# New instruction orders, a payload moved to ScalarE and filler products ahead of a decoder block with routed experts

## The chip, the cores and the metric

The kernel runs on one core of one Trainium2 chip. The metric is the device time of one execution in microseconds (us). The kernel before was run three times: 194.97, 192.9 and 196.81 us, median 194.97 us.

## The reference

Shapes: x and context are (8, 128, 128) in float32, so 8 batches of 128 tokens with 128 features; 8 heads of 16; the mask is (8, 128, 128). Cut to what matters:

```python
x = x + attn_block(layernorm(x))          # below
x = x + xattn(layernorm(x), ctx, ctx, mask)
x = x + moe(layernorm(x), gate_w, w1, w2)

def attn_block(x):                         # 8 heads, HD = 16, NQ = 8
    Q, K, V = x @ Wq + bq, x @ Wk + bk, x @ Wv + bv        # per head
    qq, kq = Q @ Wc2q + bc2q, K @ Wc2q + bc2q
    fid = (qq @ kq.T) / max(|qq| |kq|, 1e-8)
    qw = fid * (1 + 0.1 * sin(pi * fid))
    cw = Q @ K.T / sqrt(HD)
    attn = softmax(0.5 * qw + 0.5 * cw) @ V @ Wo + bo
    x1 = layernorm(x + attn) * g1 + beta1
    qm = (x1 @ W1 + b1) @ Wm + bm
    qe = tanh(qm) * cos(qm * pi / 4)
    ff = (qe @ Wqo + bqo) @ W2 + b2
    return layernorm(x1 + ff) * g2 + beta2

def xattn(q, k, v, mask):
    logits = where(mask < -1, mask, q @ k.T / sqrt(128))
    return softmax(logits) @ v

def moe(tokens, gate_w, w1, w2):           # 1024 tokens, 16 experts, 80 places each
    logits = tokens @ gate_w.T
    e, weight = argmax(logits), max(softmax(logits))
    rank = place of the token among those of its expert; kept if rank < 80
    return weight * (gelu(tokens_of(e) @ w1[e]) @ w2[e]), 0 for tokens not kept
```

## The kernel before, in words

All of it is one program in which five engines each work through a list of instructions in order and wait on counters (semaphores) that the others raise. Apart from filler products and the scores of the maxima (bf16), the work is float32. The 8 batches are taken as 4 pairs (`NPAIR`); the 64 head and batch combinations as 16 groups of four (`GROUPS`), four groups to a pair.

**Prologue.** SyncE loads x in two halves, then the weights, the context, the mask and the experts' weights. VectorE clears tiles (L703 to L709, among them `va`, L705), takes the statistics of each x tile, and `normalise(h)` (L723) makes xn. TensorE makes a row of biases (L997), turns Wq and Wk (L1001, L1002), multiplies them by the block form of Wc2q (L1005), turns xn four tiles at a time (`turn4`, L991), lays the bias row into two banks (L1012, L1014: one row, 512 columns) and adds the products for the reduced queries and keys (L1021); then come q, k and v (L1029 to L1035) and the transposes of the weights that are folded together. GpSimd makes the constants, `onesb` (L330) among them, after it has made both halves' reciprocal deviations.

**Cosine loop.** For each group TensorE makes the cosines (`cosines`, L1070, products on 32 rows), ScalarE takes the sine (L550), VectorE makes the gain from it (`gain`, L765). Between them lie the folds of the weights (`fold_ps`, `fold_sb`: L1129 to L1150 on TensorE, L554 to L567 on ScalarE, L782 to L786 on VectorE), the smallest norms (`small_known`, L787 to L789), the bf16 products from which VectorE takes row maxima (`maxima`, L1108; `maximum`, L772), and the turning and centring of the context (`turn_ctx`, `centre_ctx` L1124; `ctx_copy` L545). At the end each engine branches over a guarded path that runs for tiny norms only.

**Pipeline over pairs.** `dots` makes the scores (L1199, L1204, on 32 rows), `arg` (L835) and `exponential` (L584) the softmax's numerators, `mix` (L1217) the mixed values, `divide` the quotient, `project_input` and `project` (L1252 to L1262) the output; then `squares_1`, `rstd_1`, `qm_of`, `tanh_of` and `cosine_of` (VectorE, 13 small instructions, each waiting for the one before), `feed`, `squares_2`, `rstd_2`, `gained_out`, `x2_of`; the cross attention `turn_x2`, `logits`, `logits_scaled` (L626), `masked_maxima`, `logits_exp`, `turn_weights`, `weights_copy`, `weigh` and `x3_of` (L907, L909); then the routing: `turn_x3`, `x3_copy`, `gate`, `route` (L920 to L926), `rank`, `slots_of` (L955 to L961), `counted`, `stats_4`, `rstd_4` (L404), `payload` (L933 to L938), `gate_exp` (L652) and `gate_weight` (L949). `scatter(p)` (L455) on GpSimd issues, for each of the two batches of a pair, an indirect DMA that writes the tokens' rows to `slot_tokens` in DRAM; it waits for the slots, the gate weight, the payload and `residual_copy` (L647). `stats_4` and `payload` read the third residual `xs`.

The order of all this is an explicit list of calls on each engine, written out by hand or by a search: it stands at the end of each engine's part. A call takes its place in its engine's list, whatever it waits for.

**Experts.** When all eight scatters have landed SyncE reads the tokens back by expert, in four quarters (L289). Between the last `rank` and that read TensorE runs 34 filler products of 128x512 bf16 whose result nobody reads (L1334). Then it turns the tokens (L1339), and runs 16 experts, the first product (L1351) of one beside the second (L1365) of the one two before; ScalarE applies gelu, VectorE (L980) weighs and adds the residual, GpSimd scatters to the output (L469).

`DVE_COSINES` says which pairs' `cosine_of` VectorE does: all four. GpSimd's function of the same name is never called.

## Time and profile before

| | us |
|---|---|
| median of three runs | 194.97 |
| the three runs | 194.97, 192.9, 196.81 |
| the profiled execution, own time | 194.41 |
| its span, first to last instruction | 192.7 |
| TensorE busy | 149.3 |
| VectorE busy | 92.2 |
| ScalarE busy | 71.1 |
| GpSimd busy | 62.4 |

The mean granted TensorE clock of the profiled execution is 0.793 of full speed. In the profile's names PE is TensorE, DVE VectorE, ACT ScalarE, POOL GpSimd and SPq SyncE's DMA queue. A time in brackets at the end of a row is how long the engine had stood idle ahead of it, and which instruction ended that.

### The profile page before, as it was taken

What the parts mean: (1) busy time and instruction counts of PE and PEld (TensorE: products, weight loads), DVE (VectorE), ACT (ScalarE), POOL (GpSimd) and SP (SyncE); (2) the same over time, 40 slices, a digit from 0 to 9 for tenths busy, and PEclk for the clock granted to TensorE, in tenths of its full rate; (3) what the DMA queues carried; (4) which work ended last, traced back from release to release, by engine and by line L of the source; (5) the groups of instructions that cost most, each with busy time, mean ns of one, the idle gap of its engine ahead of it and who ended that gap; (6) DMA issues with size and microseconds to landing.
All of it is one profiled execution on the core that took longest, in us unless ns stands there. A gap on an engine that the chain in (4) does not pass through costs nothing.

```text
span 192.7 us, 2847 instructions
## 1 busy us (share of the span) xinstructions
PE 149.3 (77%) x964; PEld 109.5 (57%) x964; DVE 92.2 (48%) x338; ACT 71.1 (37%) x198; POOL 62.4 (32%) x119
## 2 busy tenths in 40 slices
PE   0699998979944999798797883864991399999960
PEld 0448776846413658465484672642340289999960
DVE  7902953384660535648939998856510000122120
ACT  2114784074480534235417845260131121222210
POOL 4570099062000000303342261540275000555561
PEclk9999999555695556969969999555597555999998
DMA  6539999998000000000000100020012850000000
GB/s 126 96 103 325 325 344 343 321 320 250 0 3 5 0 3 0 0 3 0 0 0 0 32 0 29 0 86 29 0 55 76 181 94 0 11 26 12 19 19 13
DMA packets 18790, 15.66 MB, mean 81 GB/s; under 512 B 5647, under 2 KB 14008, under 8 KB 18774
## 3 DMA queue, kind: packets, MB, share of 16 engines
q1 hardware_dynamic: 17444, 14.10, 26.0%
q0 software_dynamic: 896, 1.35, 2.2%
q8 instruction: 9, 0.15, 0.3%
q10 hardware_dynamic: 434, 0.01, 0.1%
q14 instruction: 7, 0.06, 0.1%
HBM read 12.26 MB, written 3.56 MB: 82 GB/s over the span
## 4 chain that ended last, share of the span: by engine, by line
PE 58%; DVE 15%; ACT 9%; issue 7%; POOL 6%; DMA 3%; SPq 0%; POOLq 0%
PE bank L1365 8%; PE bank L1351 8%; PE bank L1070 6%; PE bank L1204 5%; DMA G<-slot_tokens 2%; POOL slot_tokens L455 2%; DVE md L772 2%; PE bank L1021 2%; PE bank L1124 2%; PE bank L1236 2%; PE bank L1252 2%; PE bank L1199 2%; PE bank L1217 1%; ACT md L632 1%; PE bank L1253 1%
## 5 line engine op out<-in xcount | busy, mean ns | idle before, releaser
L1365 PE MATMUL bank<-w2s,G 128*80 128x128 f32 x128 | 24.8, 288 | 0.0
L1351 PE MATMUL bank<-G,w1s 128*128 128x80 f32 x128 | 24.3, 290 | 0.0
L980 DVE SCALAR_TENSOR_TENSOR md<-bank,G 80x128 f32<-80x128 f32 x16 | 5.6, 347 | 37.1 <-PE bank L1365 37.1
L469 POOL DMA_INDIRECT out<-md,G x16 | 14.6, 911 | 26.7 <-DVE md L980 20.4
L1351 PEld LDWEIGHTS bank<-G,w1s 128*128 128x128 f32 x128 | 22.1, 224 | 0.0
L835 DVE SCALAR_TENSOR_TENSOR G<-G,bank 128x512 f32<-128x512 f32 x16 | 10.3, 683 | 15.6 <-PE bank L1204 15.6
L1365 PEld LDWEIGHTS bank<-w2s,G 128*80 128x80 f32 x128 | 15.3, 162 | 0.0
L765 DVE SCALAR_TENSOR_TENSOR G<-G,bank 128x512 f32<-128x512 f32 x16 | 10.3, 680 | 10.4 <-ACT G L550 10.4
L385 POOL TENSOR_SCALAR ve<-md 128x2 f32<-128x2 f32 x4 | 0.8, 191 | 43.9 <-ACT md L598 43.8
L675 ACT ACTIVATE G<-bank 128x320 f32<-128x320 f32 x16 | 7.0, 437 | 21.3 <-PE bank L1351 21.3
L1070 PE MATMUL bank<-md,kh 32*128 32x256 f32 x64 | 13.1, 526 | 1.9 <-DVE G L765 1.6
L1070 PEld LDWEIGHTS bank<-md,kh 32*128 32x128 f32 x64 | 8.9, 246 | 6.5 <-issue 3.2
L772 DVE TENSOR_REDUCE md<-bank 128x4 f32<-128x512 f32 x16 | 10.6, 684 | 3.7 <-PE bank L1108 3.6
L1204 PE MATMUL bank<-md,kT 32*128 32x256 f32 x64 | 11.9, 502 | 0.0
L584 ACT ACTIVATE G<-G 128x512 f32<-128x512 f32 x16 | 9.6, 625 | 5.4 <-DVE G L835 5.4
L1334 PE MATMUL bank<-kTb,onesb 128*128 128x512 bf16 x34 | 10.1, 472 | 0.0
L455 POOL DMA_INDIRECT slot_tokens<-md,si x8 | 8.3, 1032 | 3.7 <-issue 1.7
L550 ACT ACTIVATE G<-bank 128x512 f32<-128x512 f32 x16 | 9.0, 604 | 1.0 <-PE bank L1070 0.9
L1339 PE MATMUL bank<-ident,G 80*128 80x80 f32 x16 | 3.1, 354 | 7.7 <-DMA G<-slot_tokens 7.7
L1204 PEld LDWEIGHTS bank<-md,kT 32*128 32x128 f32 x64 | 7.9, 258 | 1.0
L1199 PE MATMUL bank<-md,negsel 32*128 32x256 bf16 x32 | 4.1, 340 | 4.4 <-issue 4.0
L1339 PEld LDWEIGHTS bank<-ident,G 80*128 80x128 f32 x16 | 2.2, 216 | 8.8 <-DMA G<-slot_tokens 8.8
(244 smaller groups left out, 316.0 us busy)
## 6 DMA issues: line engine op xcount, KB each, us to landing
w1s<-in_L_ffn_w SPq DMA_DIRECT2D x4, 1024.0 KB, 12.2
slot_tokens<-blank SPq DMA_DIRECT2D x1, 1290.0 KB, 12.7
G<-slot_tokens SPq DMA_DIRECT2D x4, 162.5 KB, 3.8
G<-slot_tokens SPq DMA_DIRECT2D x2, 320.0 KB, 6.0
xs<-in_x SPq DMA_DIRECT2D x2, 256.0 KB, 3.6
G<-in_L_attn_W SPq DMA_DIRECT2D x2, 256.0 KB
cx<-in_ctx SPq DMA_DIRECT2D x1, 512.0 KB, 4.2
mk<-in_mask_BxSxS_fk SPq DMA_DIRECT2D x1, 512.0 KB, 5.5
```

Source lines behind the costliest of these rows:

```text
L455: g.indirect_dma_start(toks, bass.IndirectOffsetOnAxis(ap=si[:, b:b + 1], axis=0), pay[:, b, :], None, bounds_check=SLOTS - 1, oob_is_err= ...
L469: g.indirect_dma_start(rows, bass.IndirectOffsetOnAxis(ap=xd[:, e, D + 1:D + 2].bitcast(U32), axis=0), eo[:, e, :], None, bounds_check=TOK ...
L550: a.activation(group(k), ps[k % 4][:], ACT.Sin, scale=PI_IN).then_inc(s["sin_sb"], 1)
L584: a.activation(group(k), group(k), ACT.Exp).then_inc(s["exp_sb"], 1)
L765: v.scalar_tensor_tensor(group(k), group(k), 10.0, ps[k % 4][:], ALU.add, ALU.mult).then_inc(s["cos_g"], 1)
L772: v.tensor_reduce(mxp[:, batches(pr), 32 * j:32 * j + 2], ps[max_bank(k)][:].rearrange("p (b n t) -> p b n t", b=2, n=2), X, ALU.max).then ...
L835: v.scalar_tensor_tensor(group(k), group(k), 0.05, ps[k % DOT_BANKS][:], ALU.mult, ALU.add).then_inc(s["arg_sb"], 1)
L1070: return t.matmul(half_bank(bank, bb), kh[strip(j), b, :], qhm[strip(j), :, b, :], start=True, stop=True)
L1204: last = t.matmul(half_bank(k % DOT_BANKS, bb), kT[strip(j), b, :], qTm[strip(j), :, b, :], start=False, stop=(bb == 1), skip_group_check= ...
L1334: t.matmul(ps[7][:], onesb[:], kTb[:, 0, 0:HALF, :].rearrange("p b s -> p (b s)"), start=True, stop=True)
L1351: last = t.matmul(ps[5 + e % 3][:, c * CAP:(c + 1) * CAP], w1s[:, e, c * 128:(c + 1) * 128], xdT[:, e * CAP:(e + 1) * CAP], start=True, st ...
L1365: last = t.matmul(ps[EO_BANK[e % 3]][0:CAP, 0:128], hT[:, e % 3, c, :], w2s[:, e, c, :], start=(c == 0), stop=(c == 3))
```

## The change

- VectorE no longer makes the token payload. `shifts(p)` takes its place: one small instruction for the negative scaled mean (new) and the one for the gate (as before). ScalarE gets `payload(p)`: two activations of 128x128 that scale and shift.
- `onesb` becomes GpSimd's first constant; the ones in `va` are written by GpSimd, not by VectorE.
- TensorE runs 12 filler products before anything else and 3 behind the transposes of Wq and Wk. The 34 behind the last `rank` stay, with `onesb` as both operands.
- The bias row is added ahead of `normalise(0)`, and its first product runs ahead of the turning of xn.
- In the cosine loop the folds' copies on ScalarE move from behind sine 0, 3 and 6 to behind 3, 6 and 7, the turned maxima from 7 to 8, the context copies from 8, 10, 12, 14 to 8, 9, 11, 13. On VectorE gains 4 to 7 and their maxima come ahead of the folds' sums, and all gains ahead of maxima 4 to 7. On TensorE `turn_ctx(1)` comes ahead of `cosines(3)` and `centre_ctx(1)` ahead of maxima 6.
- The lists of calls of the pipeline are new on all four engines; GpSimd's never called `cosine_of` goes.

```diff
+            g.memset(onesb[:], 1.0).then_inc(s["c_ones"], 1)
...
+            g.memset(va[:, :, :, HD:2 * HD], 1.0).then_inc(s["c_va"], 1)
...
-                g.memset(onesb[:], 1.0)
...
-            rstd_1(0); scaled_tanh(0); rstd_1(1); scaled_tanh(1); rstd_2(0); rstd_2(1); rstd_3(0); rstd_1(2); scaled_tanh(2)
-            rstd_3(1); rstd_2(2); rstd_4(0); rstd_3(2); rstd_1(3); scaled_tanh(3); rstd_4(1); rstd_2(3); rstd_3(3); scatter(0)
+            rstd_1(0); scaled_tanh(0); rstd_2(0); rstd_1(1); scaled_tanh(1); rstd_3(0); rstd_2(1); rstd_1(2); scaled_tanh(2)
+            rstd_3(1); rstd_2(2); rstd_4(0); rstd_1(3); scaled_tanh(3); rstd_3(2); rstd_2(3); rstd_4(1); rstd_3(3); scatter(0)
             rstd_4(2); scatter(1); rstd_4(3); scatter(2); scatter(3)
...
+            def payload(p):
+                act.wait_ge(s["nb_sb"], p + 1)
+                if p == 0:
+                    act.wait_ge(s["c_pay"], 1)
+                for b in of_pair(p):
+                    last = a.activation(pay[:, b, 0:D], xs[:, b, :], ACT.Identity, bias=r1[:, 7, b:b + 1], scale=rstd[:, 4, b:b + 1])
+                last.then_inc(s["pay_sb"], 1)
...
+            turned_maxima(1); exponential(0); exponential(1); exponential(2); exponential(3); mixed_copy(0); exponential(4)
+            exponential(5); att_copy(0); turned_maxima(2); squares_1(0); exponential(6); exponential(7); tanh_of(0); mixed_copy(1)
+            exponential(8); qe_copy(0); att_copy(1); squares_2(0); exponential(9); squares_1(1); exponential(10); exponential(11)
+            tanh_of(1); x2_copy(0); turned_maxima(3); mixed_copy(2); logits_scaled(0); qe_copy(1); squares_2(1); exponential(12)
+            att_copy(2); logits_exp(0); exponential(13); squares_1(2); weights_copy(0); exponential(14); exponential(15)
+            tanh_of(2); x2_copy(1); mixed_copy(3); x3_copy(0); logits_scaled(1); qe_copy(2); squares_2(2); att_copy(3)
+            logits_exp(1); residual_copy(0); squares_1(3); weights_copy(1); tanh_of(3); x2_copy(2); gate_exp(0); x3_copy(1)
+            logits_scaled(2); payload(0); qe_copy(3); residual_copy(1); squares_2(3); logits_exp(2); weights_copy(2); x2_copy(3)
+            logits_scaled(3); x3_copy(2); gate_exp(1); logits_exp(3); residual_copy(2); weights_copy(3); payload(1); payload(2)
+            gate_exp(2); x3_copy(3); residual_copy(3); gate_exp(3); payload(3)
...
+            for k in range(2 * HG, GROUPS):
+                gain(k)
             for k in range(HG, 2 * HG):
-                gain(k)
...
+                maximum(k)
...
+            def shifts(p):
                 pb = batches(p)
                 dve.wait_ge(s["rstd4"], p + 1)
                 dve.wait_ge(s["oh_sb"], p + 1)
+                v.scalar_tensor_tensor(r1[:, 7, pb], mv[:, 4, pb, 0], -1.0, rstd[:, 4, pb], ALU.mult, ALU.mult).then_inc(s["nb_sb"], 1)
                 v.scalar_tensor_tensor(r1[:, 5, pb], r1[:, 0, pb], -1.0, rstd[:, 4, pb], ALU.mult, ALU.mult).then_inc(s["rx_sb"], 1)
...
+            maximum(8); arg(0); arg(1); maximum(9); arg(2); arg(3); maximum(10); maximum(11); arg(4); arg(5); divide(0); arg(6)
+            arg(7); arg(8); qm_of(0); maximum(12); cosine_of(0); divide(1); maximum(13); arg(9); maximum(14); arg(10)
+            gained_out(0); arg(11); x2_of(0); maximum(15); qm_of(1); stats_3(0); cosine_of(1); masked_maxima(0); arg(12)
+            divide(2); arg(13); gained_out(1); x2_of(1); arg(14); recip_sums(0); arg(15); stats_3(1); qm_of(2); x3_of(0)
+            cosine_of(2); masked_maxima(1); divide(3); route(0); gained_out(2); stats_4(0); x2_of(2); recip_sums(1); stats_3(2)
+            shifts(0); counted(0); qm_of(3); x3_of(1); cosine_of(3); slots_of(0); masked_maxima(2); route(1); gained_out(3)
+            stats_4(1); x2_of(3); recip_sums(2); stats_3(3); x3_of(2); gate_weight(0); stats_4(2); shifts(1); masked_maxima(3)
+            counted(1); route(2); recip_sums(3); shifts(2); slots_of(1); gate_weight(1); x3_of(3); gate_weight(2); stats_4(3)
+            slots_of(2); route(3); shifts(3); counted(2); slots_of(3); gate_weight(3)
...
+            def fill(bank, n):
+
+                for _ in range(n):
+                    t.matmul(quads(bank), onesb[:], onesb[:].unsqueeze(1).broadcast_to([128, HALF, 128]), start=True, stop=True)
+
+            pe.wait_ge(s["c_ones"], 1)
+            fill(7, 12)
...
+            maxima(8); dots(0); maxima(9); turn_maxima(1); dots(2); mix(0, 0); maxima(10); dots(4); maxima(11); mix(0, 1)
+            project_input(0); turn_back(0); dots(6); turn_att(0); turn_maxima(2); project(0); dots(8); mix(1, 0); maxima(12)
+            mix(1, 1); dots(10); turn_back(1); maxima(13); turn_qe(0); turn_att(1); feed(0); maxima(14); project_input(1)
+            project(1); mix(2, 0); maxima(15); turn_x2(0); turn_maxima(3); mix(2, 1); logits(0); dots(12); turn_qe(1)
+            turn_back(2); feed(1); project_input(2); turn_att(2); dots(14); project(2); turn_weights(0); mix(3, 0); weigh(0)
+            turn_x2(1); mix(3, 1); logits(1); turn_x3(0); turn_back(3); gate(0); turn_qe(2); feed(2); turn_att(3)
+            project_input(3); project(3); turn_weights(1); rank(0); turn_x2(2); weigh(1); logits(2); turn_x3(1); gate(1)
+            turn_qe(3); feed(3); turn_weights(2); weigh(2); turn_x2(3); logits(3); turn_x3(2); gate(2); rank(1); turn_weights(3)
+            weigh(3); rank(2); turn_x3(3); gate(3); rank(3)
+
+            fill(7, 34)
```

## Rows read from the trace of the kernel before

**Rows 1.** The page: the span, and the granted clock in 40 slices.

```profile
span 192.7 us, 2847 instructions
...
PEclk9999999555695556969969999555597555999998
```

**Rows 2.** Table by stage: length, busy time of five engines, clock, DMA share, GB/s.

```profile
60.25:106.80 46.55, 41.34 (x327) 28.75 (x328) 27.76 (x89) 19.65 (x60) 8.66 (x26) 0.76 0.01 1
...
106.80:131.30 24.50, 16.32 (x108) 12.41 (x106) 20.46 (x108) 12.93 (x54) 9.54 (x20) 0.77 0.09 28
...
155.98:186.20 30.22, 30.22 (x256) 30.00 (x255) 5.21 (x15) 7.44 (x17) 12.40 (x14) 0.86 0.06 15
```

**Rows 3.** The chain that ended last, from 130 to 155: start, length, what.

```profile
130.88 0.46 DVE xs L909
...
141.96 0.73 POOL rstd L404
142.91 0.88 ACT md L652 x4
...
146.78 2.25 DMA slot_tokens<-md,si
...
149.95 4.46 DMA G<-slot_tokens
```

**Rows 4.** Timeline around the scatters: start, length, engine, line, operation.

```profile
124.93 1.31 POOL L455 DMA_INDIRECT slot_tokens<-md,si  x1 [0.32 <-issue]
...
125.29 0.62 ACT L626 ACTIVATE md<-bank,rstd 128x128 f32<-128x128 f32 x2 [1.31 <-PE bank L1290]
...
126.54 0.98 POOL L455 DMA_INDIRECT slot_tokens<-md,si  x1 [0.30 <-issue]
...
128.54 0.38 ACT L637 ACTIVATE md<-bank 128x256 f32<-128x256 f32 x1 [0.78 <-PE bank L1236]
...
134.69 0.19 DVE L926 TENSOR_TENSOR ohb<-md,r 128x32 bf16<-128x32 f32 x1
...
138.81 0.17 DVE L949 RECIPROCAL md<-r 128x2 f32<-128x2 f32 x1 [0.35 <-ACT md L652]
...
139.30 1.04 POOL L455 DMA_INDIRECT slot_tokens<-md,si  x1 [1.62 <-DVE md L949]
```

**Rows 5.** The filler in the timeline, and the table by stretches of 2 us.

```profile
135.05 10.13 PE L1334 MATMUL bank<-kTb,onesb 128*128 128x512 bf16 x34
...
140.00:142.00 2.00, 2.00 (x10) 0.85 (x9) 0.00 (x0) 0.00 (x0) 1.54 (x4) 0.90 0.19 66
...
164.00:166.00 2.00, 2.00 (x20) 2.00 (x20) 0.35 (x1) 0.44 (x1) 0.95 (x1) 0.93 0.04 11
```

**Rows 6.** First transposes in the timeline, first expert products in the chain.

```profile
151.79 1.53 PE L1339 MATMUL bank<-ident,G 80*128 80x80 f32 x8 [6.62 <-DMA G<-slot_tokens]
...
155.98 3.84 PE bank L1351 x18
```

**Rows 7.** The chain in the prologue.

```profile
7.84 1.11 PE bank L1005 x4
...
9.81 2.00 PE bank L1012 x2
...
14.56 3.25 PE bank L1021 x16
17.82 0.86 PE bank L1029 x2
```

**Rows 8.** Timeline of the cosine loop, and the start of gain(4)'s products in the chain.

```profile
31.20 0.18 ACT L554 ACTIVATE w1m<-bank 128x8 f32<-128x8 f32 x1 [2.96 <-PE bank L1132]
...
38.55 0.18 ACT L559 ACTIVATE rin<-bank 128x8 f32<-128x8 f32 x1 [5.38 <-PE bank L1141]
...
41.67 3.77 PE bank L1070 x15
...
60.25 0.61 PE L1199 MATMUL bank<-md,negsel 32*128 32x256 bf16 x4 [3.97 <-issue]
```

More of the change, by code:

```diff
@@ L704, in _ @@
             v.memset(kpad, 0.0)
-            v.memset(va[:, :, :, HD:2 * HD], 1.0)
             v.memset(fb2[:], 0.0)
@@ L730, in _ @@
                             bcr[:].unsqueeze(1).broadcast_to([1, 2, 64]), ALU.add).then_inc(s["brow_sb"], 1)
+            normalise(0)
             normalise(1)
@@ L778, in _ @@
             maximum(1)
+            for k in range(HG, 2 * HG):
+                gain(k)
+            maximum(2)
+            maximum(3)
             dve.wait_ge(s["fold_ps"], 4)
```

114 lines of the change are left out of this document (21 added, 93 removed).

## The prediction

> **What bounds the kernel now.** I read the page's first lines, then a table of busy time by stage, then the chain of waits, then the timeline where that chain turns. The page's clock line over the 192.7 us [rows 1] alternates between full speed (2.4 GHz) and half (1.2 GHz): a busy TensorE here is often a slow one. The table by stage [rows 2] gives the four parts on which the sum rests: prologue and cosine loop up to 60.25, the pipeline over four pairs of batches up to 131.3, a stretch to the last landed scatter at 149.05, and the experts' products from 155.98 to 186.2. The last pair of parts hangs on one thing: nothing can be read back before all eight scatters into `slot_tokens` have landed. In the chain [rows 3] the reader is to see that the residual of the last pair is stored at 131.34 (130.88 + 0.46), and the last scatter issued only at 146.78, 15.4 us later.
>
> The profiled execution took 194.41 us: the span and 1.71 us around it. The median shown, 194.97, lies 0.56 above it, the three runs within 192.9 to 196.81, so I sum against 194.41 and carry that spread.
>
> **Step 1, the tail of the pipeline (orders on VectorE, ScalarE, GpSimd; payload on ScalarE).** VectorE makes the second and third gate weight in a row, the third at 138.81, behind the routing of the last pair and `payload(2)`; so the scatter of pair 1 starts at 139.30, after waiting for the gate weight (L949) [rows 4], although its slots were known long before. GpSimd then issues six scatters one after the other, each pair of batches 2.6 us (124.93 to 127.52), with `rstd_4(3)` held between them until 141.96, and the payload and gate of the last pair behind that.
>
> In the new VectorE order `gate_weight(1)` stands ahead of `x3_of(3)`, `gate_weight(2)` right behind it, `stats_4(3)` ahead of the last routing. With everything before 131.34 left where it is: `scatter(1)` runs from about 130.0 to 132.6, `stats_4(3)` is done at 132.2, `rstd_4(3)` (0.73 and a short one before it, 1.0) at 133.6, `scatter(2)` takes 133.6 to 136.2. `route(3)` ends as before at 134.9. New is that `counted(2)` now stands behind it and `rank(3)` waits for it: 2 x 0.2 plus `shifts(3)` 0.15, so the slots come at 136.6, 0.6 later than now. `gate_exp(3)` (0.88) runs 135.1 to 136.0, the payload of two batches on ScalarE, for which the nearest row is its scaled copy, 0.62 for two [rows 4], to 136.6. `scatter(3)` is then issued at 137.0 and 138.3, the second against 146.78: **8.4 us**. The cost of the moved payload: VectorE loses 0.60 and gains about 0.15 per pair, ScalarE gains 0.62; payload(1), payload(2) and gate_exp(2) (2.1 us) have to fit between the weights copy (L637, to 128.92 [rows 4]) and `x3_copy(3)`, due 0.8 after 131.34; 1.1 us is left. They stand in ScalarE's queue ahead of that copy, and TensorE's gate, the last routing and all scatters of pair 3 wait for it if they are late. Bounds: 9 at most (POOL's own four scatters close it), 5 if ScalarE is late by 2 to 3.
>
> A rule of the Trainium skill speaks against more scatters beside a working VectorE. The row first: the one scatter issued beside VectorE's two payload operations took 1.31 us, the next one 0.98 [rows 4]. "SBUF - State Buffer", section "SBUF: two separate sides", has the descriptors of a GpSimd DMA blocked while VectorE holds the shared port pair, and gives 620 ns alone against 3,100 ns. By that ratio four scatters of about 1 us would lose an estimated 10 to 16 us. By the rows it is 4 x 0.33 = 1.3 us.
>
> **Step 2, the filler behind the pipeline.** The 34 products stay, still behind `rank(3)`. They took 10.1 us: the row and the clock's rise at about 140.2 [rows 5] give 0.43 each before it and half that behind (12 x 0.43 + 22 x 0.22 = 10.0). They ended at 145.2, 6.6 us before the first data came back at 151.79; in that gap the clock fell, and the experts' products ran at the lower level until about 164.1 [rows 5, 6]. After step 1 the order in time changes: `rank(3)` ends at 135.8, the filler at 145.9; the last scatter lands at 140.6, the first quarter is back 2.7 us later, the last 5.4 us later, at 146.0 (now: landed at 146.78 + 2.25 = 149.03, first at 151.79, last at 149.95 + 4.46 = 154.41 [rows 3, 6]). The filler now ends just as the last data arrive, the transposes follow at full speed, and the first expert starts at about 147.5, as it would have without filler. 8.1 us of experts' work at the lower level (155.98 to 164.1) become 4.05: **4 us**, bounds 0 (the clock falls during the transposes, whose products are small) and 4.1; if the filler runs slow throughout (34 x 0.43 = 14.6) it ends at 150.4 and costs up to 4. I take 4, as nothing idles between filler and experts.
>
> **Step 3, filler in front.** Up to 17.8 the granted clock reads 1.00, but the durations are those of the lower level: 16 products of 128x128 take 3.25 us at 14.56, and the pair of 512-column products 2.00 at 9.81 against 0.86 at 17.82 [rows 7]. The six lines of the chain from 7.84 to 17.82 sum to 9.96 us; at the higher level half would do, 5.0 us. Against it: twelve fillers at 0.43 are 5.2 us from about 1.1, ending at 6.3, about when TensorE now begins (four small products and two transposes ahead of 7.84); three more take 0.65 to 1.3, of which a ScalarE copy between hides a part. The `memset` of `va` leaves VectorE (about 0.9, by the like sizes beside it), but the input tiles are not there much sooner. The bias row made ahead of `normalise(0)` takes its product off the gap before the transposes. Bounds: 5.0 gained and 1.0 lost (clock not lifted, fillers in the way); I take **3**, as the copies, normalisation and thin products between can't shrink and may let the clock fall again. By the clock row alone this step would be worth nothing; "TensorE: Matmul & The Clock Gate", section "What's actually happening", says the throttled level is the default and activity lifts it, which the durations here bear out and the reading of 1.00 does not.
>
> **Step 4, cosine loop.** Three waits go [rows 8]. ScalarE stands 2.96 us behind its second sine for the weight folds (28.2 to 31.2), and 5.38 us before 38.55 for the second fold; VectorE does the small-norm chain ahead of gain(4), which so comes with cosines(2) at 41.67. Now the folds' copies come behind sines 3 and 6 and gains 4 to 7 ahead of that chain. Followed through at the lower clock, cosines(2) starts at 38.2, not 41.67. What is late next: ScalarE holds sine 9 for the turned maxima and context copies until cosines(2) and its transposes are through, and the second centring product. I get the last maxima's end at 54.8, not 56.28 (60.25 - 3.97), if everything runs slow, near 52.5 if the clock rises as early as the shift puts it. The 3.97 us without a releaser ahead of the first score product at 60.25 are not touched. Bounds 0 and 4.3; I take **3**.
>
> **Step 5, the pipeline's order.** VectorE is busy 48.2 of the 71.05 us up to 131.3, but only 27.8 of the first 46.55 [rows 2]. Three reductions of maxima (0.7 each) move into its idle time there, scaled scores 8 to 15 come ahead of the cosines of their pairs (2.4 us each); but TensorE gets three maxima products more before the first projection (some 0.5 each), and payloads leave (4 x 0.45). I follow the last scores ready at some 38 us after the start instead of 46.5, with 27 us of VectorE work behind them up to the last residual, hardly idle: 68 to 69 instead of 71.05. Bounds 6 gained, 5 lost (a wrong head in an in-order queue). I take **2**. `cosine_of` on GpSimd and its wait were never used: nothing.
>
> Sum: 194.4 - 8.4 - 4 - 3 - 3 - 2 = **174.0 us**.
>
> **Rivals.** *The experts run slow again.* For it: TensorE ran the present first transposes and experts at half level although busy, so that once fallen it stays down; a filler that ends 2 us early is enough. Against: by the sum it ends 0.1 us before the last data. Step 2 gives nothing: 178. *The front filler does not lift the clock* before the projections: steps 3 and 4 give 1 instead of 6, or the middle loses 3 instead of gaining 2; 179 to 183 with either outcome for the experts. *The scatters are held by VectorE*: each of the four waits out one whole operation of 0.7 us more, 2.8 together: 177; this is the mechanism of the Trainium skill's page on SBUF named above. *The change doesn't do what it says*: scatter(1) still waits late because ScalarE reaches gate_exp(1) late; tail 0, experts 0: 186. *Slower:* the clock stays low through the pipeline, because products on 32 rows crowd out the full ones. TensorE's work there is 41.34 x 0.76 + 16.32 x 0.77 = 44.0 us at full clock [rows 2]; all at half it is 88.0, 17 above 71.05. The clock did fall in stretches of 32-row products (about 34 and 58 [rows 1]) and rise in others. With the experts' 26.0 (30.22 x 0.86) also at half, 22 more on 30.2: 194.4 + 17 + 22 - 8.4 - 6 = 219. It decides from about 20 us lost together; against it is that the full-size products stay in the mix, and mean clock there is 0.76.
>
> **Chances.** Main 0.48, experts slow 0.24, front or middle lost 0.17, scatters held 0.04, no effect in the tail 0.05, slower 0.02. The measurement tells about 2% (3.9 us) from no change; below 191: 0.94, within: 0.04, above: 0.02. The range 168 to 185 leaves out under 0.2; the main case's own is 170 to 178.
>
> **What would show it right or wrong.** Right: the last scatter issued within 8 us of the last residual; no gap over 1 us between filler and transposes; the first 18 expert products in about 2 us, not 3.84 [rows 6]; the 512-column bias products at 0.86 per pair; cosines' idle lines of ScalarE gone. Wrong: the first score product not before 56; last residual later than 125; filler ended before the data and experts slow. A middle of over 75 us would overturn step 5.

## The result, and the profile after

The changed kernel takes 163.02 us (median of 161.01, 162.24, 163.8 and 172.18), the kernel before 195.53 beside it: ratio 0.8334, 95% interval 0.81 to 0.8569. The ratio goes by the faster executions of both kernels; the slower ones were granted a lower clock (0.775 of full speed on average in the execution of 172.18 us, against 0.862 in the one of 161.01). I had predicted 174.0 with a range of 168 to 185. The direction was right; the time lies 11 us below the forecast and 5 us below the range.

The execution profiled first was the 172.18 us one, the longest of the four, so I read a second profile of the same kernel (run e1 below, 162.05 us). Its page, the span and the granted clock in 40 slices, answers to [rows 1]:

```profile
span 160.3 us, 2882 instructions
...
PEclk9999999879955579959999598555559999999996
```

The table by stage of the same profile (columns as in [rows 2]: from and to, length, busy time of TensorE, its weight loads, VectorE, ScalarE, GpSimd, granted clock, DMA share, GB/s):

```profile
22.19:44.14 21.95, 19.19 (x130) 12.37 (x131) 15.41 (x32) 15.50 (x32) 11.43 (x13) 0.92 1.05 325
44.14:110.86 66.72, 55.48 (x432) 40.18 (x431) 50.01 (x205) 35.69 (x124) 19.80 (x49) 0.76 0.09 28
110.86:119.00 8.14, 5.18 (x18) 2.50 (x19) 3.65 (x30) 3.62 (x9) 5.31 (x7) 0.50 0.22 73
...
127.64:153.90 26.26, 26.21 (x256) 25.98 (x255) 5.21 (x16) 7.44 (x17) 12.46 (x14) 1.00 0.11 23
```

The same table of the kernel before follows. Both are cut at the same events: first cosine, first score product, last residual, last scatter issued.

```profile
26.49:60.25 33.76, 26.87 (x129) 16.96 (x130) 17.35 (x35) 15.41 (x32) 11.42 (x13) 0.72 0.65 200
60.25:131.30 71.05, 57.66 (x433) 41.17 (x433) 48.23 (x196) 32.58 (x113) 18.20 (x46) 0.76 0.04 11
131.30:146.78 15.48, 11.95 (x43) 5.20 (x43) 5.61 (x40) 3.72 (x11) 6.81 (x10) 0.71 0.11 39
```

Read side by side, the 32.4 us between the two profiled executions (194.41 and 162.05) are:

| stage (us) | before | after | gained | I had said |
|---|---|---|---|---|
| start to first cosine | 26.49 | 22.19 | 4.3 | 3 |
| first cosine to first score product | 33.76 | 21.95 | 11.8 | 3 |
| first score product to last residual | 71.1 | 66.7 | 4.4 | 2 |
| last residual to last scatter issued | 15.44 | 8.14 | 7.3 | 8.4 |
| last scatter to end of experts | 9.2 + 30.2 | 8.6 + 26.3 | 4.5 | 4 |

Four terms came within 2.4 us. One, the cosine loop, is 8.8 us off, and it is what put the time outside the range.

These are the tail in the chain and in the timeline of e1; they answer to [rows 3, 4]:

```profile
110.41 0.46 DVE xs L882
...
114.48 0.40 issue
...
115.15 0.88 ACT md L632 x4
116.02 0.78 ACT md L626 x2
117.00 0.49 issue
117.72 0.98 POOL slot_tokens L427
...
119.00 2.25 DMA slot_tokens<-md,si
```

```profile
110.26 1.04 POOL L427 DMA_INDIRECT slot_tokens<-md,si  x1 [1.83 <-ACT md L626]
...
113.84 1.05 POOL L427 DMA_INDIRECT slot_tokens<-md,si  x1 [0.20 <-issue]
...
117.72 0.98 POOL L427 DMA_INDIRECT slot_tokens<-md,si  x1 [1.56 <-ACT md L626]
119.00 0.98 POOL L427 DMA_INDIRECT slot_tokens<-md,si  x1 [0.30 <-issue]
```

The pair-1 scatters now start before the last residual (stored at 110.86), pair 2's run 3 us behind it, and what the last pair's wait for last comes from ScalarE: the gate exponential, which starts when VectorE's `shifts(3)` is done, then the payload. The front (chain: start, length, what) answers to [rows 7] and shows the filler at work: the pair of 512-column products took 2.00 us before, 1.05 now, the 16 products behind it 3.25 and now 1.85.

```profile
1.04 5.30 PE bank L966 x12
...
8.40 1.05 PE bank L987 x2
...
11.67 1.85 PE bank L998 x16
13.52 0.86 PE bank L1006 x2
...
127.64 2.01 PE bank L1327 x18
```

The last of these rows is the first 18 expert products: 2.01 us where [rows 6] have 3.84.

### The profile page after: what moved, and what is told of

Its sections match the earlier page's. It is cut to its first block, busy times and chain, and to the rows that moved or that the text cites. A ratio compares the mean times of both kernels' runs of the same rounds, so it can differ in the third digit from the quotient of the medians.

```text
span 170.4 us, 2882 instructions
## 1 busy us (share of the span) xinstructions
PE 145.8 (86%) x979; PEld 103.0 (60%) x979; DVE 89.4 (52%) x333; ACT 74.0 (43%) x206; POOL 63.6 (37%) x120
## 4 chain that ended last, share of the span: by engine, by line
PE 61%; DVE 12%; ACT 9%; DMA 6%; issue 4%; POOL 3%; ACTq 1%; SPq 1%; DVEq 0%; POOLq 0%
PE bank L1341 8%; PE bank L1327 7%; PE bank L1181 5%; PE bank L1047 5%; PE bank L1194 3%; DMA G<-slot_tokens 3%; PE bank L1101 2%; DMA bcr<-in_L_attn_bc2q 2%; PE bank L1085 2%; DVE md L751 2%; DVE md L839 2%; PE bank L1229 2%; PE bank L1254 2%; PE bank L1235 2%; PE bank L1176 2%
## 5 line engine op out<-in xcount | busy, mean ns | idle before, releaser
L1341 PE MATMUL bank<-w2s,G 128*80 128x128 f32 x128 | 23.3, 274 | 0.0
L1327 PE MATMUL bank<-G,w1s 128*128 128x80 f32 x128 | 21.3, 258 | 0.0
L1327 PEld LDWEIGHTS bank<-G,w1s 128*128 128x128 f32 x128 | 18.7, 191 | 0.0
L966 PE MATMUL bank<-onesb 128*128 128x512 bf16 x49 | 15.7, 492 | 1.0 <-POOL onesb L306 1.0
L1181 PE MATMUL bank<-md,kT 32*128 32x256 f32 x64 | 13.7, 566 | 0.0
L966 PEld LDWEIGHTS bank<-onesb 128*128 128x128 bf16 x49 | 5.7, 121 | 9.6 <-issue 6.1
L1047 PE MATMUL bank<-md,kh 32*128 32x256 f32 x64 | 9.5, 504 | 0.7 <-DVE G L744 0.4
L1181 PEld LDWEIGHTS bank<-md,kT 32*128 32x128 f32 x64 | 9.1, 295 | 1.2
L1085 PE MATMUL bank<-kTb,qTb 32*128 32x256 bf16 x32 | 7.5, 382 | 1.8 <-DVE G L744 1.2
L1047 PEld LDWEIGHTS bank<-md,kh 32*128 32x128 f32 x64 | 6.4, 245 | 2.8 <-ACT md L502 1.0
```

The lines of the kernel that those rows point to most:

```text
L966: t.matmul(quads(bank), onesb[:], onesb[:].unsqueeze(1).broadcast_to([128, HALF, 128]), start=True, stop=True)
L1047: return t.matmul(half_bank(bank, bb), kh[strip(j), b, :], qhm[strip(j), :, b, :], start=True, stop=True)
L1085: last = t.matmul(half_bank(max_bank(k), bb), qTb[strip(j), b, :], kTb[strip(j), :, b, :], start=True, stop=True)
L1181: last = t.matmul(half_bank(k % DOT_BANKS, bb), kT[strip(j), b, :], qTm[strip(j), :, b, :], start=False, stop=(bb == 1), skip_group_check= ...
L1327: last = t.matmul(ps[5 + e % 3][:, c * CAP:(c + 1) * CAP], w1s[:, e, c * 128:(c + 1) * 128], xdT[:, e * CAP:(e + 1) * CAP], start=True, st ...
L1341: last = t.matmul(ps[EO_BANK[e % 3]][0:CAP, 0:128], hT[:, e % 3, c, :], w2s[:, e, c, :], start=(c == 0), stop=(c == 3))
```

## The experiments

Each run was compared with the kernel before on the same chip; the times are medians of a run's executions, and stage lengths are from its one profile. The executions of one kernel spread widely (the kernel before took 189 to 201 us over all runs). In the changed kernel the time follows the mean granted clock; in the kernel before it does so only roughly (190.72 us at 0.79, 194.19 at 0.802). So I read stages with their clock beside them.

**e1, the changed kernel again.**

> The changed kernel once more, unaltered, for a profile beside its 163 us median (the one at hand was its slowest execution, 172.18 us at a mean granted clock of 0.775). Theory 1 (the orders and the cosine loop save the time, the clock only spreads it): the new profile is 161 to 164 us, its prologue and cosine loop end at 48 us as before, its tail is the same (last scatter 7 to 8 us behind the last residual), and the stretch from the first score product to the last residual, 73.1 us in the slow profile, is 62 to 66 us at a clock above 0.75 where that profile had 0.50. Theory 2 (something else than the clock was late in the slow execution, a transfer or the tail): the stretch stays at 71 to 73 us, and the difference stands behind 121 us.

Measured: 162.63 us (160.18 to 171.65). The profile is the one above. In the execution of 172.18 us the same two stages read:

```profile
21.92:47.94 26.02, 23.68 (x130) 14.02 (x132) 15.37 (x32) 15.46 (x32) 11.42 (x13) 0.70 1.02 318
47.94:121.02 73.08, 62.53 (x433) 43.95 (x431) 50.25 (x205) 35.71 (x124) 19.96 (x49) 0.66 0.03 10
```

4.1 and 6.4 us longer, at 0.70 and 0.66 of full clock for 0.92 and 0.76; the tail behind them is the same to 0.02 us (8.12 and 8.14). So the clock goes with the spread, as theory 1 said, but not only in the pipeline: my "cosine loop as before, 48 us" missed by 4, and the pipeline's 66.72 us lie just above its 62 to 66.

What makes the clock fall in one execution and not in another isn't the program. The same kernel was profiled once more (e18, below). TensorE's instructions start at the same time, to 0.01 us, in it and in the execution of 172.18 us from 6.2 us to 25.1; then the clock falls in the latter alone. The columns are those of the stage tables, the clock third from the end; first the 172.18 us execution, then e18:

```profile
24.00:26.00 2.00, 2.00 (x16) 1.61 (x15) 2.00 (x4) 1.25 (x3) 2.00 (x4) 0.86 1.05 365
```

```profile
24.00:26.00 2.00, 2.00 (x18) 1.64 (x16) 2.00 (x4) 1.25 (x3) 2.00 (x4) 1.00 1.05 360
```

**e2, e3, e5: the edits of prologue and cosine loop one by one, on the kernel before.** The edits are those of the diff; for e2 its hunks on `onesb`, `va`, `fill` and the bias row, for e5 the three hunks of the cosine loop, for e3 both:

```diff
 # e2 and e3, TensorE's front
+            pe.wait_ge(s["c_ones"], 1)
+            fill(7, 12)
...
+            fill(7, 3)
 # e3 and e5, VectorE
             maximum(1)
+            for k in range(HG, 2 * HG):
+                gain(k)
```

> The kernel before with only the edits of the prologue: the 12 and 3 filler products in front, the bias row ahead of the layer norm, the ones of the values on GpSimd. Theory 1: the cosines start at 21.9 us in place of 26.5, the rest is unchanged, so the time is 195 - 4.6 = 190.4 (ratio 0.977). Theory 2 (the front filler sets the phase in which the clock is granted later, and this is what makes the pipeline shorter): 182 or less, with the granted clock from the first score product to the last residual well above the 0.71 or so of the kernel before.

> The kernel before with the edits of the prologue and the new arrangement of the cosine loop on the three engines, but with the old orders of the pipeline and the payload on VectorE. Theory 1: the loop saves 3.5 us more by itself, and the 3.97 us stall ahead of the first score product stays, since it belongs to the old order (scores first, their waits in the old sequence): 187 us, first score product at 52 us. Theory 3 (the stall belonged to the cosine loop's arrangement): the stall falls below 1.5 us here too, first score product at 48 us, time 183.

> The kernel before with only the new arrangement of the cosine loop. Theory A (the loop's gain is its order, and through it the clock, which stays at full level because TensorE no longer pauses in it; the 4 us stall ahead of the first score product is a separate thing that only the front filler removed): granted clock 1.00 from the first cosine to 43 us, last cosines done about 8 us earlier than before, but the stall of some 4 us is still there; first score product at 60.25 - 8 = 52 us, time 186 to 188. Theory B (the new order also removes the stall): first score product at 48 us, 183. Theory C (the loop gains nothing without the front filler, whose earlier start decides the clock): first score product at 58 us or later, 192 or more.

Measured: e2 184.52 us (184.09 to 191.71), e3 181.21 (180.08 to 182.88), e5 185.06 (182.48 to 189.43); the kernel before 196.25 beside the first two, 195.12 beside the third. The stage tables, first e2 (loop, pipeline, tail), then e3 (pipeline, tail; its loop ran 21.64 to 41.74 at clock 1.00), then e5 (loop):

```profile
22.22:53.50 31.28, 27.05 (x128) 16.62 (x129) 16.39 (x34) 15.04 (x32) 11.43 (x13) 0.69 0.85 263
53.50:124.65 71.15, 57.72 (x433) 41.27 (x433) 49.33 (x200) 32.97 (x114) 18.20 (x46) 0.76 0.04 11
124.65:140.10 15.45, 11.74 (x43) 5.15 (x43) 5.59 (x39) 3.73 (x11) 6.81 (x9) 0.72 0.11 39
```

```profile
41.74:118.06 76.32, 63.64 (x433) 45.79 (x433) 51.60 (x203) 33.48 (x114) 18.34 (x46) 0.67 0.12 35
118.06:133.50 15.44, 10.89 (x43) 4.93 (x43) 5.59 (x39) 3.73 (x11) 6.80 (x10) 0.78 0.11 39
```

```profile
26.88:49.20 22.32, 18.86 (x128) 12.09 (x129) 15.82 (x33) 15.56 (x32) 11.19 (x13) 0.92 0.94 291
```

(The "stall" of the expectations is the 3.97 us of [rows 8] in which TensorE stands ahead of the first score product with nothing to wait for.) In e2's profile everything behind the loop is as before, 71.15 and 15.45 us; 4.3 us are gained ahead of the cosines and 2.5 in the loop, where the stall has gone: 187.71 us, between theory 1's 190.4 and theory 2's 182. Three of its other executions took 184.09 to 184.52 us at a mean clock of 0.787 to 0.788, where the profiled one had 0.794, so their 3 us less aren't explained by the mean clock and stay open. Theory 1 was wrong on e3 as well: no stall, first score product at 41.74 and not 52; theory 3, that the arrangement removes the stall, fits (a pause of 0.91 us, for VectorE). In e5 theory B comes nearest (49.20; 182.87 in the profiled execution), and C, that it needs the front filler, falls:

```profile
49.20 0.61 PE L1195 MATMUL bank<-md,negsel 32*128 32x256 bf16 x4 [2.13 <-DVE G L765]
```

What ends the pause is VectorE's last gain, no longer "issue" as in [rows 8].

Three things follow. First, the loop's arrangement alone, with no filler in front, takes it from 33.8 to 22.3 us. Second, the loop's 11.8 us can be split by an estimate: at nearly one mean clock, 0.69 and 0.70, the old arrangement takes 31.28 (e2, without the stall) and the new one 26.02 (the 172 us execution), 5.3 us for the arrangement; the clock's rise from 0.70 to 0.92 gives 4.1 more (26.02 to 21.95); the stall gives 2.5 (33.76 to 31.28, the clock there a little lower too, 0.69 for 0.72). The parts are read across kernels whose clock fell at different places, so only their sum is measured. Third, a gain made here is not kept in full. From e2 to e3 the loop is 11.2 us shorter and the old pipeline behind it 5.2 us longer, its clock 0.67 for 0.76; the medians differ by only 3.3, the profiled executions by 7.6.

**e4, e6, e10, e15, e16, e9: the front filler and the stall.** In e4 both `fill` calls in front are gone; in e6 they are products of 4 columns, as many as before; e10, e16 and e15 have 1, 4 and 8 of these in place of all 15; e9 is the kernel before with 15 of them:

```diff
-            fill(7, 12)
+            tiny(12)        # t.matmul(ps[7][:, 0:4], onesb[:], onesb[:, 0:4], ...)
```

> The changed kernel without its 12 and 3 filler products in front (nothing of the computation is left out). Theory 1: the prologue falls back to about 4 us longer at the lower clock (512-column products of the bias row 2.0 us a pair, not 1.05) and nothing else changes: 167 us. Theory 2 (the filler also decides the clock of the later stages): more than 6 us are lost, 170 us or above. Rival 3 (the transposes' order and the bias row did the work and the filler none): under 1 us lost.

> The changed kernel with its 12 + 3 front filler products cut from 512 columns to 4 each: the same number of instructions in TensorE's stream, next to no work for the clock. Theory A1 (the stall ahead of the first score products depends on the length or position of the instruction stream): the gap there is 1.2 to 1.5 us as in the changed kernel, while the prologue is the slow one of the run without filler (cosines at 26.4 us); time 165.8 - 3 = 163 to 164. Theory A2 (the stall depends on when the branch is reached, or on the clock): the gap is 4 us as in the run without filler, 165.5 to 168.5 us.

> The kernel before with 15 products of 4 columns in front of TensorE's stream, nothing else but the ones matrix written first. Theory P (the 4 us stall behind the branch ahead of the first scores depends on where the code after it lies in TensorE's instruction stream): the 3.97 us 'issue' gap falls to what VectorE's last gain allows, under 1 us, and all else, the clock included, stays as in the kernel before: about 191 us. Rival (the stall belongs to the order of before, whatever the position): the gap stays, 195.

> The changed kernel with a single product of 4 columns in place of its 12 + 3 front filler products. With none of them the gap ahead of product 9 of the maxima was 4.10 us and with 15 it was 1.43. Theory P1 (only the position counts, in some granule larger than one instruction): the gap stays at about 4 us, 165.5 us in all. Theory P2 (any product ahead of the first wait, which starts the engine's stream early, is enough): 1.4 us, 163.

> The changed kernel with 8 products of 4 columns in front in place of the 12 + 3 of 512. With 0 and 1 the pause behind the branch was 4.1 us, with 15 it was 1.4. If position in the stream decides: either 4.1 or 1.4 us, no value between, and the run then falls in line with that; a value between, near 2.7 us, would speak for a cost per instruction.

> As the run with 8, with 4 tiny products in front: 4.1 or 1.4 us behind the branch and nothing between if position decides (if 8 gives 4.1, so does this one); a value near 3.4 us would speak for a cost per instruction.

Measured: e4 168.52 us (165.41 to 171.47) against e1's 162.63, with its first cosine at 26.42, so the filler is worth 4.2 us at its place, and 3.7 (profiled executions) to 5.9 us (medians) in all, nearest theory 1 (the other edits of the front are worth no more than 0.1: 26.49 to 26.42); e6 167.5 (165.4 to 167.77), first cosine at 26.56: the same number of products with next to no work in them left the prologue as slow as none did (theory A1 had that right; its 163 to 164 us was wrong, for the reason below). e10, e16 and e15 were executed once each: 165.54, 168.07 and 167.59 us. The timeline behind the branch (TensorE's first maxima product there), from top to bottom e4, e10, e16, e15, each from its own trace:

```profile
49.72 0.58 PE L1083 MATMUL bank<-kTb,qTb 32*128 32x256 bf16 x2 [4.10 <-issue]
```

```profile
49.58 0.58 PE L1089 MATMUL bank<-kTb,qTb 32*128 32x256 bf16 x2 [4.07 <-issue]
```

```profile
49.71 0.58 PE L1089 MATMUL bank<-kTb,qTb 32*128 32x256 bf16 x2 [4.20 <-issue]
```

```profile
51.85 0.58 PE L1089 MATMUL bank<-kTb,qTb 32*128 32x256 bf16 x2 [1.23 <-DVE G L744]
```

With 0, 1 and 4 products in front the engine stands 4.1 to 4.2 us with nothing to wait for; with 15 (1.43 in e6, where the branch is reached within 0.13 us of e4's time) it waits only for VectorE's last gain. That is a jump and no cost per instruction. With 8 it waits for VectorE too (1.23), but e15's clock had fallen in the loop (0.75 for e16's 0.95) and it came to the branch at 50.6 us, 5 us later than the others, so e15 isn't a clean comparison. In e9, with 15 small products, the stall went from the old kernel as well:

```profile
59.50 0.61 PE L1206 MATMUL bank<-md,negsel 32*128 32x256 bf16 x4 [0.62 <-DVE G L765]
```

But no saving shows there: e9 took 195.98 us against 198.12, ratio 1.0018 (0.982 to 1.0216), where theory P had 191. Its profiled execution, 197.04 us, ran at a lower clock than the kernel before's, 0.64 in the loop and 0.66 in the pipeline. Nor does one show in e6 against e4 (profiled executions 165.4 and 165.78). The stages of these two, e4 first, cosine loop and pipeline:

```profile
26.42:49.96 23.54, 18.03 (x130) 11.69 (x132) 17.30 (x35) 15.56 (x32) 11.43 (x13) 0.96 0.94 287
49.96:114.20 64.24, 53.64 (x433) 38.69 (x431) 48.38 (x201) 35.70 (x123) 19.81 (x49) 0.77 0.04 12
```

```profile
26.56:47.45 20.89, 18.05 (x131) 11.67 (x132) 15.29 (x32) 15.48 (x32) 11.42 (x13) 1.00 1.00 314
47.45:114.20 66.75, 55.24 (x433) 39.86 (x431) 49.86 (x204) 35.71 (x124) 19.51 (x49) 0.76 0.04 12
```

The loop is 2.65 us shorter and the pipeline 2.5 us longer. In both the clock is at half level from about 48 and back at full between 61 and 62, whether the scores began at 50 or at 47.5. At 62 e6 is 11 products ahead (100 for 89), but from 72 to 76 its clock is at half level once more (0.52 and 0.63), where e4's is 1.00, and by the third residual of the first pair the lead is gone (stored from 87.55 in e6, from 86.95 in e4). What makes the stall stays open. Fifteen small products ahead of the branch removed it in both kernels, but it also went in e5, where the number of TensorE's products ahead of the branch is that of the kernel before and only their order differs, so a count alone is not the rule.

**e7: the payload back on VectorE,** in the new order at the place of `shifts`, and off ScalarE:

```diff
+                for b in of_pair(p):
+                    last = v.tensor_scalar(pay[:, b, 0:D], xs[:, b, :], mv[:, 4, b, 0:1], rstd[:, 4, b:b + 1], ...)
+                last.then_inc(s["pay_sb"], 1)
```

> The changed kernel with the eight payload rows back on VectorE, inside its new order at the place of the shifts. Theory A (the searched orders made the tail shorter, the engine of the payload matters little): VectorE gets 4 x about 0.35 us more behind the last third-norm residual, ScalarE loses 0.86 us at the end, so the last scatter moves by -0.5 to +1 us: 162 to 164. Rival (the move to ScalarE is what brought the scatters forward): the last scatter is 2 us or more later, 165 or above.

Measured: 163.3 us (162.12 to 171.11), against 162.63. Its pipeline and tail:

```profile
45.29:112.01 66.72, 55.42 (x433) 40.12 (x431) 51.23 (x208) 33.56 (x118) 19.37 (x49) 0.76 0.06 19
112.01:120.15 8.14, 4.96 (x17) 2.49 (x18) 4.26 (x32) 2.85 (x7) 5.78 (x7) 0.50 0.22 73
```

66.72 and 8.14 us, to the hundredth those of the changed kernel. Moving the payload to ScalarE is worth nothing in this order. e7 is also e3 with the new orders of the pipeline and nothing else of weight: the orders alone shortened the tail, from 15.44 to 8.14 us. Which of the four engines' orders did it, no run separates.

**e14: no filler behind the pipeline** (`fill(7, 34)` deleted).

> The changed kernel without the 34 filler products behind its pipeline. My step 2 said that the filler now bridges to the experts and is worth 4 us against experts that begin at the lower clock: first 18 expert products 4.05 us in place of 2.0, experts 30 us in place of 26.2, time 166 to 167. Rival (the experts lift the clock by themselves within 2 us): 163 to 164.

Measured: 168.44 us (165.68 to 175.61), more than the 166 to 167 expected; its profiled execution 165.68 against e1's 162.05. The first 18 expert products, from the chain, then the experts in the table by stage:

```profile
127.31 3.84 PE bank L1326 x18
```

```profile
127.31:157.51 30.20, 30.19 (x257) 29.96 (x255) 5.20 (x15) 7.45 (x17) 12.43 (x14) 0.86 0.05 14
```

Both are those of the kernel before: 3.84 us [rows 6], and 30.20 us where [rows 2] have 30.22, against 26.26 with the filler. Eighteen products at half level, and the clock up only later. This is step 2 of the prediction, 4 us, at its size (3.94); the rival, that the experts lift the clock by themselves within 2 us, falls.

**e8, e11, e12, e17, e18: more filler, in TensorE's pauses.** e11 adds products around the last maxima and the first scores; e8 adds 22 of them (its expectation miscounts them as 26) between the waits of the last third, and has 36 behind; e12 has both, 38 behind, and some between the token transposes; e17 has 13 more in pauses that e12 still shows; e18 is the changed kernel beside e17.

```diff
+            pe.wait_ge(s["cos_g"], 13)
+            fill(0, 2)                    # e11, e12, e17: between maxima(6) and (7)
...
+            fill(0, 5)
             maxima(8); dots(0)
+            fill(2, 4)
...
-            weigh(3); rank(2); turn_x3(3); gate(3); rank(3)
+            fill(2, 1); weigh(3); rank(2); fill(2, 2); turn_x3(3); fill(2, 1); gate(3); fill(2, 5); rank(3)
```

> The changed kernel with 2, 5 and 4 more 512-column filler products in TensorE's pauses around the last maxima and the first scores (banks that are free there). Theory A (the clock falls at 44 us because TensorE stood still for half of the stretch from 40 to 44 us, and the stretch from 44 to 57 us is bound by TensorE at the lower level): the clock stays at its full level to 57 us or longer and the first two pairs' scores and mixes come 3 to 5 us earlier; 157 to 160 us. Rival (the lower level comes anyway, after so long a time at the full one, and the gain only moves): the time stays at 161 to 164.

> The changed kernel with 26 further 512-column filler products spread singly between the waits of the last third of the pipeline (into a bank that is free there), and 36 in place of 34 behind it; an attempt at a faster version. Theory A (from about 98 to 120 us the clock is at its lower level because TensorE idles for 8 us of the last 16, and its small products are then 0.65 to 1.2 us long where they are 0.4 to 0.7): the clock is granted from about 100 us on, the last scatter is issued 3 to 5 us earlier, 158 to 160 us. Rival (the fillers themselves stand in the way at the lower level, 0.43 us each, and the waits there are for VectorE and ScalarE anyway): no gain or 1 to 3 us lost, 162 to 166.

> The changed kernel with the fillers of the run before, those between the late stages, 38 behind the pipeline and 2, 3 and 2 between the four groups of token transposes. Theory A: the two gains add, last scatter near 113 us, and the experts keep the full clock (26.2 us, not the 29 or so of the run with late fillers alone), 154 to 158 us. Rival (what one filler gains the clock takes back later in the same run): 160 us or above.

> Run e12's kernel with 13 more filler products in the pauses that its profile still shows: 3 and 1 ahead of the third pair's query transposes (clock at 0.57 from 80 to 84 us there), 8 in place of 2 ahead of the last residual's transposes (1.95 us waiting for VectorE) and 8 in place of 5 ahead of the last rank. Theory A: the two remaining stretches at the lower level go, 152 to 154 us. Rival (those pauses end when the other engines do, and the products only delay what follows): 154 to 156, no different from e12.

> The changed kernel unaltered, beside run e17 on the same chip, to compare the two: 161 to 164 us median; with the fillers in all pauses the other one is 5 to 6 per cent faster.

Measured: e11 160.05 us (156.14 to 162.81), just above theory A's 157 to 160, e8 162.52 (161.03 to 165.16), where its rival had 162 to 166, e12 155.49 (154.48 to 157.6), e17 155.41 (153.2 to 165.33) with e18 at 162.45 (160.46 to 164.0) on the same chip; the ratios of these two to the kernel before are 0.8001 (0.7944 to 0.8058) and 0.832 (0.8251 to 0.8388). By them e17 is some 4% faster than the changed kernel, where I had expected 5 to 6; it is not measurably different from e12, and the two are the fastest versions of the study. The 13 extra products bought nothing (its rival). e11's profile fell on an execution of 162.28 us whose cosine loop ran largely at half level, before its fillers come; from there to 84 us its clock was 1.00, and its lowest time, 156.14, lies 4 us below the changed kernel's lowest. e12's pipeline and tail, and e17's clock:

```profile
42.67:102.31 59.64, 49.96 (x454) 34.45 (x453) 49.43 (x204) 36.18 (x123) 19.67 (x49) 0.97 0.13 38
102.31:109.81 7.50, 6.24 (x24) 2.41 (x25) 3.71 (x30) 3.61 (x9) 5.76 (x7) 0.64 0.24 80
```

```profile
PEclk9999999999999999999999965999999999999997
```

With some 22 products more inside it (x454 for x432) the pipeline is 7.1 us shorter than the changed kernel's, clock 0.97 for 0.76. e8 alone gained nothing. Its pipeline is 66.38 us, 0.3 shorter, and its rows show two reasons more. Its tail is 8.15 us at clock 0.68 (8.14 at 0.50): that stretch hangs on VectorE, ScalarE and GpSimd. And 36 products behind the pipeline ended at 121.99, 0.27 us before the first tokens were back:

```profile
113.86 8.13 PE L966 MATMUL bank<-onesb 128*128 128x512 bf16 x36
122.26 0.50 PE L1316 MATMUL bank<-ident,G 80*128 80x80 f32 x4 [0.27 <-DMA G<-slot_tokens]
...
124.21 0.54 PE L1316 MATMUL bank<-ident,G 80*128 80x80 f32 x4 [0.72 <-DMA G<-slot_tokens]
...
125.54 4.05 PE L1328 MATMUL bank<-G,w1s 128*128 128x80 f32 x18
```

The transposes then trickled in with pauses of 0.2 to 0.72 us, the clock fell between 124 and 126, and the experts took 28.96 us: my first rival, "the experts run slow again", in a kernel of my own. With products between the transposes (e12) the first 18 took 2.01 us again. How large a pause is too large isn't shown: in e18, the changed kernel, one of 1.13 us stands between the transposes and the first 18 took 2.01.

**e13: the old orders with all of e12's fillers,** that is e3 with `fill` at the same places:

```diff
             weigh(1); turn_x2(2); rank(0); logits(2) ...      # order of the kernel before
+            fill(2, 1); weigh(1) ... fill(2, 1); logits(2) ...
```

> The kernel before with the edits of prologue and cosine loop, its old pipeline orders, payload on VectorE, and the fillers of run e12 at the same places (two around the last maxima, five ahead of the first scores, four behind them, singly between the late stages, 38 behind, 2, 3, 2 between the token transposes). Against e12 it differs by the orders and the payload alone, both with the clock held up. Theory O (the new orders themselves are worth about what I forecast for the middle and the tail, 2 + 8.4 us, and the rest of the gain was the clock): e12 is 9 to 12 us faster than this one; this one 164 to 168 us. Theory K (the orders mattered in the main through the clock): the difference is 6 us or less, 158 to 161.

Measured: 173.39 us (171.94 to 175.89); the profiled executions are 172.57 and, for e12, 154.48. Pipeline and tail of e13:

```profile
44.94:112.65 67.71, 57.29 (x454) 39.16 (x453) 49.52 (x200) 32.65 (x113) 18.18 (x46) 0.85 0.07 20
112.65:128.67 16.02, 14.06 (x53) 6.12 (x53) 5.58 (x39) 3.72 (x11) 6.80 (x10) 0.77 0.11 37
```

Tail 16.02 against 7.50, pipeline 67.7 (clock 0.85) against 59.6 (0.97), first scores 2.3 us later. The fillers gain 7.8 us with the old orders (181.21 to 173.39) and 7 with the new ones, so they and the orders add. The orders are worth 18 us with the fillers, and 18.6 without (e3 to e1; some 4 of these are the experts, which start at half level in e3). Theory K falls. Theory O is nearer, but the difference is twice what it said and the clock was not held up in both, 0.85 in one pipeline and 0.97 in the other: the 18 us are what the orders do together with what the clock does under them.

## Why the prediction was 11 us too high

**Step 1 (tail, 8.4 us) was right:** 7.3 measured. The length does not move with the clock: 15.44, 15.45, 15.44 and 16.02 us in four profiles with the old orders (clocks 0.71 to 0.78), 8.12, 8.14, 8.14 and 8.15 in four with the new ones (0.50 to 0.68); e12 and e17, with more filler, both have 7.50, at clocks of 0.64 and 1.00. The part given to the payload's move was of no weight: by e7 the payload's engine does not matter in this order. The step implied 7.0 us between the last residual and the last scatter (131.34 to 138.3) and it is 8.14. In e1's chain the gate exponential starts 4.3 us behind the residual, not 3.8; it and the payload take 1.65 us, not 1.5 (the payload of two batches 0.86 by the timeline, not the 0.62 of the nearest row); and GpSimd issues 0.9 us behind the payload's end, not 0.4. The rule of the Trainium skill that I weighed ("SBUF - State Buffer", "SBUF: two separate sides") did not show in e1: the longest of the eight scatters, beside a working VectorE, took 1.26 us, the others 0.97 to 1.05.

**Step 2 (filler, 4 us) was right at its size:** 26.26 us of experts against 30.20 without it. It has little room: e8 lost the clock with a filler that ended 0.27 us before the first tokens.

**Step 3 (front, 3 us) was right in mechanism,** 4.3 measured, inside its bounds, 4.2 of them the filler (e4).

**Step 4 (cosine loop, 3 us, bounds 0 to 4.3) is the one that failed,** with 11.8. It is too far off for any bound to help: all five upper bounds together (9, 4.1, 5, 4.3 and 6) give 166.0 us, still above the 163.0 measured. Up to the end of the last maxima product, where the branch is reached, the loop took 29.8 us before and takes 20.2 in e1; "followed through at the lower clock" allowed that part 1.5 us, or 3.8 if the clock rose a little earlier. By the estimate above, the arrangement was worth 5.3 at nearly equal clock, so that the waits were sized too small, and the clock, which in the sum fell much as before, gave 4.1 more (0.92 in e1, 1.00 in e3). I had priced the order with the old clock in place, although the page's clock line [rows 1] shows the fall from full to half among the waits of [rows 8]. And "the 3.97 us without a releaser ... are not touched" was false: they went, for 2.5. By e6 and e9 that part was not what made the total smaller.

That the new arrangement holds the clock up is seen often and not always: of the 17 profiles with it, 14 have a mean clock of 0.92 to 1.00 in the loop and three have 0.69 to 0.75 (the 172.18 us execution, e11, e15); the three with the old one have 0.64 to 0.72. Closing TensorE's pauses is the likely reason, but it isn't shown to be enough, since the clock also fell in an execution with the same instructions at the same times.

**Step 5 (pipeline's order, 2 us)** came to 4.4 at the same mean clock, 0.76, inside its bounds of 6 gained. It is undersized for another reason too: in e3 the old pipeline, started earlier, runs slower (76.32 us at 0.67; 71.15 at 0.76 in e2), the new one takes 66.7. Set beside e3, the new orders do 9.6 us in the pipeline, a part of it through the clock.

**The signs named ahead.** Right: no pause over 1 us between filler and transposes in e1, 2.01 us for the first 18 expert products, last residual at 110.9 and so before 125, pipeline under 75. Missed narrowly: last scatter 8.14 us behind the last residual, where I had set 8. Half right: the 512-column bias pair 1.05, not 0.86; ScalarE's longest wait in the loop 1.63 us, where [rows 8] have 2.96 and 5.38. None of the signs of a failure came, but they looked to one side only: a first score product at 56 or later would have told against me, one at 44.14, where my steps 3 and 4 put it at 54, I had no sign for. One reading was wrong: the fall of the clock at about 58, put down to products on 32 rows, stands in the 3.97 us in which TensorE did nothing:

```profile
58.00:60.00 2.00, 0.00 (x0) 0.00 (x0) 0.16 (x1) 0.00 (x0) 0.00 (x0) 0.62 0.02 4
```

**The range** failed because its lower end, 168, took in none of this: the terms of the loop and of the pipeline share one cause, the clock, and their errors add on one side (8.8 and 2.4 us; the front adds 1.3, the experts 0.5, and the tail takes back 1.1). The rivals were all on the side of less gain. The slower case, clock low throughout, did not occur.

## What to carry to other kernels

Where the page's clock line alternates, price a reordering twice, once with the clock as it was and once with it up, and put both into the range: an order that closes TensorE's pauses pays in waits and, in most executions here, again in clock. A gain at one stage may be paid back at the next (e3, e6), so only the end counts; run each part alone and together. Cheap products into free banks, placed in the pauses, gave 4% more here; ahead of the experts they had to reach up to the moment when the data arrive, and stand between their pieces.

## What I had not expected of the hardware

- A pause of 4.1 us behind a branch came or went with small products put in front of TensorE's stream, 45 us ahead of it: 4.10, 4.07 and 4.20 us with 0, 1 and 4 of them, 1.43 (a wait for VectorE) with 15. It went as well when only the order of the products ahead changed.
- One kernel on one core ran from 160.18 to 171.65 us in one run, and with the same instructions at the same times up to 25.1 us the clock fell in one execution and not in another; its stages lengthened with the granted clock (26.02 and 73.08 us at 0.70 and 0.66, 21.95 and 66.72 at 0.92 and 0.76), while the tail stayed at 8.1.
- A filler that ended 0.27 us before the data still lost the clock for the first experts (4.05 us for 18 products); the small transposes behind it came with pauses of 0.2 to 0.72 us, and with products in these pauses the clock stayed.
